# Two attention layers: every engine works through the scores in groups of two slots, with the weighted sum in tiles of 32 columns

## What was changed

The loops of all engines go over 6 groups (c) in place of 12 slots, and a group holds the slots of both heads. TensorE computes both heads' scores, and behind them the weighted sum of all three key tiles of an earlier group and its denominators. VectorE takes both maxima, then one subtraction over both heads, now of 208 of 384 columns; GpSimd takes the other 176 in one operation, and only after VectorE's is done. The weighted sum is split into matmuls of 32 columns at four column positions. Two folds become one reduction. The denominators are no longer spread by a matmul and inverted in six parts, but turned, added and inverted as [128, 3, 2], widened and turned back. The lags are 7, 9 and 10 groups.

```diff
-SHIFT_DVE = 128
-SHIFT_LAG = 15
-EXP_LAG = 16
-PV_LAG = 18
-PV_TILES = [[0, 1], [2], [3, 4], [5], [6, 7], [8], [9, 10], [11], [12, 13], [14], [15, 16, 17], []]
-DEN_PAIRS = [[], [0], [], [1, 2], [], [3], [], [4, 5], [], [6], [], [7, 8]]
+SHIFT_DVE = 208
+POOL_BEHIND = True
+SHIFT_LAG, EXP_LAG, PV_LAG = 7, 9, 10
+PV_COLS = 32
+DEN_PAIRS = [[0], [1, 2], [3], [4, 5], [6], [7, 8]]
+FREE_AT = [1, 1, 3, 3, 5, 5]
...
+        def shift_part(engine, par, c, q0, q1):
+            x = prob[par][:, :, 3 * c:3 * c + 3, q0:q1]
+            m = mx[par][:, :, q0:q1].unsqueeze(2).broadcast_to([P, 2, 3, q1 - q0])
+            return engine.tensor_tensor(x, x, m, ALU.subtract)
...
+            def weigh(t, par, c):
+                if c == 0 and not before(t, 1):
                     pe.wait_ge(pv_copied, t)
-                for kt in PV_TILES[v]:
-                    if kt % 3 == 0:
-                        pe.wait_ge(v_in[kt // 3], 16 * (t // JB + 1))
-                        pe.wait_ge(exp_done, SLOTS * t + 2 * (kt // 3) + 2)
+                pe.wait_ge(v_in[c], 16 * (t // JB + 1))
+                pe.wait_ge(exp_done, slot(t, c, 1))
+                for kt in range(3 * c, 3 * c + 3):
                     for e in range(2):
-                        mm = nc.tensor.matmul(psum[e * D:(e + 1) * D, 6, 0:CH], vst[:, kt, e * D:(e + 1) * D],
-                                              prob[par][:, e, kt, :], start=(kt == 0), stop=(kt == KT - 1))
-                for j in DEN_PAIRS[v]:
+                        for d in range(e * D, (e + 1) * D, PV_COLS):
+                            mm = nc.tensor.matmul(psum[d:d + PV_COLS, 6, 0:CH], vst[:, kt, d:d + PV_COLS],
+                                                  prob[par][:, e, kt, :], start=(kt == 0), stop=(kt == KT - 1),
+                                                  tile_position=(0, d))
+                for j in DEN_PAIRS[c]:
...
             def body(t, par):
+                for c in range(KC):
+                    for e in range(2):
+                        bank_free(t, c, e)
+                        if c == TURN_AT and not before(t, 1) and live(t - 1):
+                            turn(t - 1, e)
+                        if c == BROADCAST_AT and not before(t, 1) and live(t - 1):
+                            broadcast_max(t - 1, e)
+                        if c == DEN_TURN_AT and e == 0 and not before(t, 3) and live(t - 3):
+                            turn_den(t - 3)
+                        if c == DEN_SPREAD_AT and e == 0 and not before(t, 3) and live(t - 3):
+                            spread_den(t - 3)
+                        if live(t):
+                            scores(t, par, c, e)
+                    tv, pv, cv = behind(t, par, c, PV_LAG)
                     if live(tv):
+                        weigh(tv, pv, cv)
...
         def _(act):
             def body(t, par):
+                for c in range(KC):
+                    te, pe_, ce = behind(t, par, c, EXP_LAG)
+                    if c == EVACUATE_AT and not before(t, 2) and live(t - 2):
+                        copy_weighted(t - 2)
+                    for e in range(2):
+                        if e == 0 and live(te):
+                            exponential(te, pe_, ce, 0)
+                        if live(t):
+                            copy(t, par, c, e)
+                        if c == BROADCAST_AT and not before(t, 1) and live(t - 1):
+                            copy_max(t - 1, 1 - par, e)
                     if live(te):
+                        exponential(te, pe_, ce, 1)
...
         def _(pool):
+                    for c in range(KC):
+                        if c == 0:
+                            pool.wait_ge(mx_ready, unit(t, 1))
+                        pool.wait_ge(copied, slot(t, c, 1))
+                        if POOL_BEHIND:
+                            pool.wait_ge(dve_shifted, group(t, c))
+                        shift_part(nc.gpsimd, par, c, SHIFT_DVE, CH).then_inc(pool_shifted, 1)
...
         def _(dve):
+            def fold_tiles(t, e):
+                dve.wait_ge(maxed, maxed_count(t, KC - 1, e))
                 if not before(t, 1):
+                    dve.wait_ge(turned, unit(t - 1, e))
+                nc.vector.tensor_reduce(fold[e][:, :], run[e].rearrange("p r q -> p q r"), AX.X, ALU.max)\
+                    .then_inc(folded, 1)
...
+            def invert(t):
+                dve.wait_ge(den_turned, t + 1)
...
+                groups = spare(0).rearrange("p r (e o i) -> p r e o i", e=2, o=2)[:, :, :, :, 0]
+                nc.vector.tensor_reduce(dsum[:, :, :], groups, AX.X, ALU.add).then_inc(den_summed, 1)
...
+                nc.vector.reciprocal(dcol[:, :, :], dsum[:, :, :]).then_inc(inverted, 1)
...
+                nc.vector.tensor_copy(dwide.rearrange("p r (e i) -> p r e i", e=2),
+                                      dcol[:, :, :].unsqueeze(3).broadcast_to([P, 3, 2, D])).then_inc(widened, 1)
...
             def body(t, par):
+                for c in range(KC):
+                    if c == DEN_TURN_AT and not before(t, 3) and live(t - 3):
+                        invert(t - 3)
+                    if c == DEN_SPREAD_AT and not before(t, 3) and live(t - 3):
+                        norm(t - 3, 1 - par)
+                    for e in range(2):
+                        if c == TURN_AT and not before(t, 1) and live(t - 1):
+                            reduce(t - 1, e)
+                        if c > 0 and live(t):
+                            maximum(t, par, c, e)
+                            if c == KC - 1:
+                                fold_tiles(t, e)
+                    ts, ps, cs = behind(t, par, c, SHIFT_LAG)
                     if live(ts):
+                        shift(ts, ps, cs)
```

More of the change, by code:

```diff
@@ L549, in attention_stage @@
         run, fold, mx, mcol = bufs["run"], bufs["fold"], bufs["mx"], bufs["mcol"]
[L550 to L551 removed]
+        den, dsum, dcol, dwide = bufs["den"], bufs["dsum"], bufs["dcol"], bufs["dwide"]
+        pvr, ob = bufs["pvr"], bufs["ob"]
+        ones, ident = bufs["ones"], bufs["ident"]
         q_in = [sem(f"q_in{p}") for p in range(2)]
@@ L572, in attention_stage, with slot, pv_count, maxed_count @@
         block = ctx.enter_context(nc.Block())
+        def slot(t, c, e):
+            return 2 * KC * t + 2 * c + e + 1
         def scored_count(g):
[L575 to L581, removed]
+            return 4 * KC + g
+        def pv_count(t, c):
+            return 2 * KC + KC * t + c + 1
+        def maxed_count(t, c, e):
+            return 2 * (KC - 1) * t + 2 * (c - 1) + e + 1
+        def group(t, c):
+            return KC * t + c + 1
         def unit(t, e):
@@ L590, in live, with s_bank, spare, spare_bank @@
             return not isinstance(t, int) or 0 <= t < NB
[L592 to L599, removed]
+        def s_bank(e):
+            return psum[:, 3 * e:3 * e + 3, 0:CH]
+        def spare(e):
+            return psum[:, 3 * e:3 * e + 3, CH:512]
+        def spare_bank(e, r):
+            return psum[:, 3 * e + r, CH:512]
         pv_bank = psum[:, 6, 0:CH]
         den_bank = psum[:, 7, 0:CH]
-        def chunk_of(par, s):
-            c, e = divmod(s, 2)
+        def chunk_of(par, c, e):
             return prob[par][:, e, 3 * c:3 * c + 3, :]
@@ L609, in three, with behind @@
             return x.rearrange("p (r q) -> p r q", r=3)
[L611 to L618, removed]
+        def behind(t, par, c, lag):
+            d = (lag - c + KC - 1) // KC
+            return t - d, (par + d) % 2, c - lag + d * KC
+        def shift_part(engine, par, c, q0, q1):
+            x = prob[par][:, :, 3 * c:3 * c + 3, q0:q1]
+            m = mx[par][:, :, q0:q1].unsqueeze(2).broadcast_to([P, 2, 3, q1 - q0])
+            return engine.tensor_tensor(x, x, m, ALU.subtract)
         def blocks(engine, body):
@@ L634, in _ @@
                     t = pair * JB + j
-                    sp.wait_ge(scored, scored_count(SLOTS * (t - 1) - 1))
+                    sp.wait_ge(scored, scored_count(slot(t - 2, KC - 1, 1)))
                     for half in range(2):
@@ L642, in _ @@
                         for c in range(KC):
-                            sp.wait_ge(scored, scored_count(SLOTS * (t - 1) + 2 * c + 1))
+                            sp.wait_ge(scored, scored_count(slot(t - 1, c, 1)))
                             for w in range(2):
@@ L662, in _ @@
         def _(pe):
[L663 to L672, removed]
@@ L674, in turn, with bank_free @@
-            def turn(t, s, e):
-                pe.wait_ge(folded, 2 * unit(t, e))
+            pe.sem_inc(scored, 4 * KC)
+            pe.sem_inc(pv_done, 2 * KC)
+            def bank_free(t, c, e):
+                if c > 0 or not before(t, 1):
+                    pe.wait_ge(copied, slot(t, c - 1, e) if live(t) else slot(NB - 1, KC - 1, 1))
+                if c == BROADCAST_AT + 1 and not before(t, 1) and live(t - 1):
+                    pe.wait_ge(mx_ready, unit(t - 1, e))
```

(145 more changed lines are left out.)

69 lines of the change are left out of this document (16 added, 53 removed).

## The program it belongs to

```python
# layer 0
w_attn = jax.nn.softmax(jnp.einsum('ncq,nck->nqk', q, k * scale), axis=2)
a = jnp.einsum('nqk,nck->ncq', w_attn, v).reshape(bx, cx, hx, wx)
out = jnp.einsum('oc,bchw->bohw', proj_w, a) + proj_b[None, :, None, None]
# layer 1
scores = jnp.einsum("bhqd,bhkd->bhqk", q, k) * scale
attn = jax.nn.softmax(scores, axis=-1)
o = jnp.einsum('bhqk,bhkd->bhqd', attn, v)
```

## Where the time went without the edit

| what | value |
|---|---|
| profiled execution | 4705.96 us, span 4703.8 us |
| PE busy, whole span | 4551.0 us (97%) |
| DVE / ACT / POOL busy, whole span | 3318.6 / 2820.0 / 2314.1 us (71% / 60% / 49%) |
| stretch of attention from 1000 to 1500 us: PE / DVE / ACT / POOL busy | 495.42 / 412.94 / 380.13 / 317.56 us, granted clock 1.00 |
| same stretch: running maximum on DVE (L851), mean | 1352 ns |
| same stretch: subtraction on DVE (128x384), on POOL (128x768), mean | 863 ns, 2020 ns |
| same stretch: folds on DVE (L856, L858), mean | 719 ns, 1312 ns |
| same stretch: reciprocal on DVE (L871, 128x64), mean | 527 ns |
| same stretch: copy of scores, exponential on ACT, mean | 1130 ns, 1164 ns |

### Its profile

How to read it: one execution, slowest core, us unless ns; L and a number is a source line. 1 busy time by engine, 2 the same in 40 slices (tenths; PEclk the granted TensorE clock), 3 DMA queues, 4 the chain that set the end, 5 groups by cost and what they waited for, 6 DMA issues and landing times. The chain is left out here.

```text
span 4703.8 us, 77022 instructions
## 1 busy us (share of the span) xinstructions
PE 4551.0 (97%) x25368; PEld 2453.8 (52%) x25368; DVE 3318.6 (71%) x3948; ACT 2820.0 (60%) x2981; POOL 2314.1 (49%) x1160
## 2 busy tenths in 40 slices
PE   7997999999999999998999979999999999999989
PEld 4554555555555555554555545555555555555545
DVE  4224888888888888888433358888888888888872
ACT  1113777777777777776001137777777777777750
POOL 0001666666666666666100026666666666666650
PEclk9999999999999999999999999999999999999999
DMA  4334121211111111110444431111111111111206
GB/s 192 131 124 118 25 61 28 54 35 45 42 45 45 37 45 35 48 43 32 167 146 149 147 104 31 50 38 42 46 41 45 37 47 34 50 37 45 59 20 214
DMA packets 234728, 321.66 MB, mean 68 GB/s; under 512 B 12080, under 2 KB 221104, under 8 KB 233648
## 3 DMA queue, kind: packets, MB, share of 16 engines
q1 hardware_dynamic: 214512, 292.61, 21.3%
q10 hardware_dynamic: 20160, 28.32, 1.6%
HBM read 188.76 MB, written 132.12 MB: 68 GB/s over the span
## 5 line engine op out<-in xcount | busy, mean ns | idle before, releaser
L618 POOL TENSOR_TENSOR prob<-prob,mx 128x768 f32<-128x768 f32 x1152 | 2293.1, 2025 | 2227.6 <-ACT mx L763 2227.6
L756 ACT ACTIVATE prob<-psum_att 128x1152 f32<-128x1152 f32 x1152 | 1302.3, 1130 | 587.1 <-DVE run L851 510.5
L700 PE MATMUL psum_att<-qst,kst 128*128 128x384 f32 x6912 | 1513.4, 354 | 44.6 <-DMA kst<-qk_scratch 27.4
L769 ACT ACTIVATE prob<-prob 128x1152 f32<-128x1152 f32 x1152 | 1340.8, 1164 | 356.2 <-DVE prob L618 355.2
L700 PEld LDWEIGHTS psum_att<-qst,kst 128*128 128x128 f32 x6912 | 1156.5, 189 | 452.3 <-issue 427.1
L713 PE MATMUL psum_att<-prob,vst 128*64 128x384 f32 x6912 | 1348.3, 502 | 15.4 <-ACT prob L769 9.2
L851 DVE TENSOR_TENSOR run<-psum_att,run 128x1152 f32<-128x1152 f32 x768 | 1039.1, 1353 | 370.1 <-PE psum_att L700 359.8
L618 DVE TENSOR_TENSOR prob<-prob,mx 128x384 f32<-128x384 f32 x1152 | 1015.5, 882 | 1.7 <-ACT mx L763 1.7
L713 PEld LDWEIGHTS psum_att<-prob,vst 128*64 128x64 f32 x6912 | 405.4, 136 | 532.1 <-issue 491.0
L721 PE MATMUL psum_att<-prob,const_sb 128*32 128x384 f32 x6912 | 677.1, 494 | 0.0
L321 PE MATMUL psum<-xc_l,wq 128*128 128x384 f32 x1536 | 504.1, 489 | 10.8 <-DVE hl_l L426 5.6
(11 more groups left out here) (53 smaller groups left out, 1633.6 us busy)
## 6 DMA issues: line engine op xcount, KB each, us to landing
qk_scratch<-hl_l SPq DMA_DIRECT2D x48, 1536.0 KB, 5.6
qst<-qk_scratch SPq DMA_DIRECT2D x192, 384.0 KB, 5.4
kst<-qk_scratch SPq DMA_DIRECT2D x192, 192.0 KB, 3.3
v_scratch<-vo_l SPq DMA_DIRECT2D x24, 768.0 KB, 3.5
vst<-v_scratch SPq DMA_DIRECT2D x96, 192.0 KB, 2.5
att_scratch<-ob ACTq DMA_DIRECT2D x96, 192.0 KB, 1.9
attc_l<-att_scratch SPq DMA_DIRECT2D x24, 768.0 KB, 6.0
x_sb<-in_x SPq DMA_DIRECT2D x8, 1152.0 KB, 14.3
```

The costliest lines, as they stand in the source:

```text
L618: return engine.tensor_tensor(x[:, :, q0:q1], x[:, :, q0:q1], m, ALU.subtract)
L700: mm = nc.tensor.matmul(psum[:, 3 * (s % 2) + k, 0:CH], kst[:, e, (3 * c + k) * P:(3 * c + k + 1) * P], qst[par][:, 2 * w + e, :], start=( ...
L756: nc.scalar.activation(chunk_of(par, s), s_bank(s), ACT.Copy).then_inc(copied, 1)
L769: nc.scalar.activation(x, x, ACT.Exp, scale=SCALE).then_inc(exp_done, 1)
```

## Expected

TensorE was taken to bound both attention stages, busy 495.42 of 500 us. Some 0.4 us less in each of 576 groups gave 230 us, with some 10 us added at the ends; predicted 4475 us, 8 in 10 between 4395 and 4590.

## Timing with the edit

Faster: a run takes 3.8% less time than it did.

The kernel after takes 4527.65 us, the median of four runs (4523.9 to 4528.25), against 4706.63 us before in the same comparison. The ratio is 0.9617, with a 95% interval from 0.9601 to 0.9634: 179 us less. The profiled execution has a span of 4526.1 us.

A forecast was written before the change was run, and what follows sets the result against it.

The forecast's parts named there:

- The sum of TensorE's pieces: TensorE's attention sequence: two slots take 5.83 us before, a group 5.29 to 5.68 after, some 0.4 less; times 576, 230 us.
- the lag: At the ends of the kernel: the longer lag between stages adds some 10 us.
- The split of the weighted sum into 32 columns: TensorE's weighted sum: twice as many records at half the slope (0.08 against 0.16 us) cost the same; 2.08 us a group.
- The ring of scores, maximum and copy: TensorE's score banks: the ring takes about 3.8 us a bank, below 5.4, so it should not hold TensorE.
- the new denominators' path: The changed handling of the denominators: claimed to be about even in cost.
- The strongest way to slower: Joint subtraction delays the next group's first maximum and two copies; TensorE waits for banks, 6.2 us a group, about 4900 us; slower 0.12.
- VectorE's lighter work: VectorE: joint subtraction about 1.45 us against 2 x 863 ns; folds 2.7 against 4.1 us a block.

## Review

### Why the prediction was right, and which of its steps missed

The kernel became 179 us faster (4706.63 to 4527.65), and 231 us (4475) had been forecast. Main cause: TensorE bounds both attention stages and turns from one kind of matmul to another less often. With the gap in its sequence closed and TensorE busy for 500 of 500 us, the kernel took 4397.89 us; with the old interleaving of scores and weighted sum put back into that kernel, and TensorE still busy 495.62 of 500 us, it took 4598.29. Of these 200 us some 28 are a wait that the split brought (TensorE for ScalarE's copy that widens the inverted denominators, 30.5 us against 2.3), and 172 are the price of ten more runs of matmuls in each of 96 blocks, 0.18 us a run. The equal tiles of the weighted sum and the denominators are worth another 0.15 us a group, some 86 us of TensorE's sequence by the starts. The rest of the 309 us between 4706.63 and 4397.89, some 50, was not tried alone; in it, TensorE's waits for VectorE's folds fell from 38.6 to 5.9 us.

That the forecast came within 53 us is in part luck: TensorE's sequence gave more than was forecast, and a wait that had been ruled out took 130 us of it back.

- **The sum of TensorE's pieces** was right. It was read from the starts in the trace of before: 5.83 us for two slots, and for a group after 5.29 to 5.68 us, with 0.4 us less taken as likely (the middle of the range is 0.35 less). Measured were 5.35 us, 0.48 less. By 576 groups that is 276 us, a little above the 230 us of the sum. The sum as written, 230 us less and 10 more for the lag, gives 4486 us and not 4475; no reason stands for the other 11.
- **The split of the weighted sum into 32 columns** had been priced as neutral for itself, since twice the records run at half the slope, 0.08 us each, and as a gain where its tiles equal those of the denominators. This held: with 64 columns the weighted sum and the denominators behind it took 0.15 us a group more. The kernel took 4567.79 us, only 40 more, as a part of the longer sequence went into waits that were there. The Trainium skill has a rule that bears on it: by its page "TensorEngine Tiling (Array Packing)", section "Tiling Modes", changing the tiling mode drains TensorE, and changing only the tile does not. The trace agrees, with a price: 24 records of 32 columns followed by denominators of the same tiles take 1.96 us, 12 records of 64 columns in front of the other tiles 2.09.
- **The ring of scores, maximum and copy** was the step that missed. It had been said that this ring takes about 3.8 us a bank, below a group's 5.4, and should not hold TensorE. It did, once in a block, for 1.35 us (120.8 us in 90 waits). What was left out of the ring was an operation of the new denominators' path, which had been called about even: the copy that widens the inverted denominators on VectorE. In sum that path is even on VectorE (before, six reciprocals of 527 ns a block, 3.2 us; now 0.17, 0.19 and 2.0 us), but it now stands in one piece ahead of both maxima. The copy takes 2.0 us in the mean, and 92 of the 96 run beside GpSimd's subtraction, which the gate starts right behind VectorE's; the four with nothing beside them took 0.36 us; the long copy holds up the two maxima, the copies of the scores behind them, and so TensorE's banks. With that one copy on ScalarE the kernel took 4397.89 us, 130 us less. So a gain of 309 us was there, of which 130 were given back.
- **The strongest way to slower** had the right kind of chain, a delayed maximum and a late bank, but blamed the joint subtraction and let it strike in every group. The joint subtraction took the forecast 1.45 us in five of six groups and 3.03 us in the sixth, where GpSimd ran beside it, and TensorE did not wait there.
- **VectorE's lighter work** was counted as free room and not as a condition. It is one: with TensorE's order alone changed in the kernel before, the time rose to 4781.72 us, since TensorE waited for the folds (up to 2.05 us each beside GpSimd) 238.9 us, where it had waited 38.6. The forecast folds of 2.7 us a block in the kernel after took 2 x 1483 ns, 2.97 us. Which of the changes on the other engines makes the room (the single fold, the gated joint subtraction, the new order) was not tried one by one; taking away the gate alone cost 91 us (4619.07).

### What to carry to other kernels

Where TensorE bounds a stage, read the starts of its runs of matmuls, take slope and fixed part of each kind apart, and put runs of one kind, and kinds with equal tiles, next to each other; here that was worth 0.48 us of a group's 5.83. Then look for the engines that free its banks: every operation that a change adds to them on the way from scores to free bank must be priced beside what GpSimd does at that moment, and not by its size; a copy of 384 elements cost 1.35 us of TensorE's time in a block of 35.39. Before an order of TensorE is changed, ask behind what ScalarE does the work that TensorE will now want first: cutting the weighted sum in two and asking for its first part before ScalarE had that exponential ready made the kernel 5080.43 us.

### What the runs showed of the hardware

- VectorE's copy from SBUF to SBUF (128x384) took 359 to 361 ns in the four of 96 blocks in which GpSimd was idle, and 1.76 to 2.41 us in the other 92. All 92 ended 0.21 to 0.22 us after GpSimd's operation (1233.92 against 1233.69 us, 1163.12 against 1162.90), however long they took: by that the copy did not run at a lower rate, it was held until GpSimd was done. A subtraction of two SBUF operands (128x1248) took 1.44 us alone, and 3.03 to 3.60 in the rows shown beside GpSimd, while a maximum with one operand in PSUM kept 1.35 us. By the Trainium skill, page "GPSIMD Engine Reference", section "Key points", GpSimd shares its SBUF interfaces with VectorE, with contention for instructions in a two-port mode or with two SBUF inputs. The subtraction and the maximum agree with it; in which mode the copy ran, no row shows.
- GpSimd can lose too: its operation of 128x1056 took 2.48 us behind the gate, and 3.07 us in the mean in the run without it (18.43 us for six). Three of those six took some 2.5 us (2458 ns the shortest) and three some 3.7 (3753 the longest); the long ones are those beside which a subtraction of VectorE was at work. But beside a copy of VectorE that was held, GpSimd's operation kept 2.45 us (1231.24).
- At a steady clock of 1.00, each extra run of matmuls cost TensorE between 0.13 and 0.25 us that its matmuls do not account for: 24 records of the weighted sum took 1.96 us in one run and 1.42 + 0.67 in two, 12 matmuls of scores 2.31 us in one run and 1.31 + 1.25 in two.
